# A state-space mixer and a channel mixer on one core: xn turned by VectorE and DMAs, LN2 to x1n rebuilt, a new order on four engines

## Chip, core and metric

One NeuronCore of a Trainium2 chip runs the kernel. The metric is the device time in microseconds; the median of several runs counts. Engine names in rows: PE is TensorE (PEld its weight loads), DVE is VectorE, ACT is ScalarE, POOL is GpSimd, SP is SyncE (SPq its DMA issues).

## The reference

x is (2, 4096, 512) in float32; D_HIDDEN is 128. LN is a layer norm over the 512 channels without weights.

```python
def attn(x):                                # x is LN(x)
    delta = softplus(x @ Wdelta + bdelta)
    A_bar_log = delta * -softplus(A)
    B_bar = delta * (x @ Wb + bb)
    A_log_cum = clip(cumsum(A_bar_log, axis=1), -20.0, 20.0)
    A_log_cum_shifted = concatenate([0, A_log_cum[:, :-1]])
    h = exp(A_log_cum) * cumsum(B_bar * exp(-A_log_cum_shifted), axis=1)
    return h @ Wc + bc + x @ Wd + bd

def ffn(x):                                 # x is LN(x)
    xr = mu_r * x + (1.0 - mu_r) * x_prev   # x_prev: one token back
    xk = mu_k * x + (1.0 - mu_k) * x_prev
    return sigmoid(xr @ W_r.T) * (square(relu(xk @ W_k.T)) @ W_v.T)

x = x + LN(attn(LN(x)))
out = x + LN(ffn(LN(x)))
```

## The kernel before

Work goes by tiles of 512 tokens, 16 in all (`NT`), the two batches alternating (`par`). A tile is four blocks (`tb`) of 128 tokens, and the 512 channels are four chunks (`c`). Every float32 product is made of three float32r matmuls, hi x hi, hi x lo, lo x hi (`three`, L222 to L226): each operand is rounded into a hi part, mostly by ScalarE, and VectorE subtracts to get the lo part.

For one tile: LN1 gives xn (statistics on VectorE in `norm_stats`, scales on GpSimd in `scales`, the normalisation on ScalarE). TensorE transposes xn block by block into PSUM (`t1`, L272); ScalarE rounds it into xT_hi (`xT_hi_block`, L427) and VectorE makes xT_lo (`xT_lo_block`, L609). `proj` makes z and b. From z ScalarE and VectorE make softplus, the decays and the recurrence (`softplus_clamp`, `log_decay`, `recurrence`), which end in h_hi and h_lo (L642, L645). `att_x` and `att_h` add x Wd and h Wc; `ln2_stats` adds the bias and takes statistics, ScalarE normalises in place (`u2_block`), GpSimd adds x (`x1_add`, L866). `ln3_stats` and `x1n_block` (L681, VectorE) make x1n, TensorE transposes it (`t2`, L284), ScalarE copies it to x1T, moved by one column (`x1T_block`). `scale_prev` (ScalarE, L457) and `mix` (VectorE, L657) make the mixed input, once for k and once for r, `mix_round` and `mix_rest` its hi and lo parts. `k_product`, then relu and square (`k_square` on ScalarE, `k_lo` on VectorE, L649 and L651), `r_product` with `sigmoid` (ScalarE), `v_product`, `gate` (VectorE, L689), the last normalisation (`u4_block`) and the last sum on GpSimd (`y_add`).

The order is written out by hand, a program per engine; `run` (L158) calls `first`, `step(1)`, a hardware loop of two steps, two more steps and `last`. TensorE in step t does the projections of tile t, the k product of tile u = t - 1, the attention of tile t with the xn transposes of tile t + 1 between its blocks, the r product of u with the x1n transposes of t in it, and the v product of u:

```python
proj(t, (w_done, 4 * t - 7), (w_done, 4 * t - 6))
k_product(u)
att(t, t1_next=more)
r_product(u, 0); r_product(u, 1); r_product(u, 2)
t2(t, 0, more); t2(t, 1, more)
r_product(u, 3)
t2(t, 2, more); t2(t, 3, more)
for tb in V_ORDER:
    v_product(u, tb)
```

Each engine waits for semaphores and runs its own list in order, so that what stands behind a waiting instruction waits too. PSUM has eight banks: two for k and r, z and b (used again for attention and v), two more for those, and two (`tr`) for the transposes. SP issues in each step the load of the next x of the same parity, once x1 no longer needs the old one, and the store of the tile before.

Of the kernel before, what the change touches and what calls it, by code (L numbers as in the profile page):

```python
# [5 lines left out]
ALU = mybir.AluOpType  # L6
# [6 lines left out]
TB = TILE // P  # L13
EPS = 1e-5
# [4 lines left out]
def state_space_mixer_and_channel_mixer(nc, x_in, vectors, bc, bd, w_delta, w_b, w_c, w_d, w_r, w_k, w_v, out):  # L19

# [9 lines left out]
    with ExitStack() as ctx:  # L43
# [25 lines left out]
        x1n = sb("x1n", [P, TB, DM])  # L69
        x1T = sb("x1T", [P, CH, TILE + 1])  # L70
# [4 lines left out]
        mixf = sb("mixf", [P, CH, TILE])  # L75
        soft = sb("soft", [P, TILE])
        delta = sb("delta", [P, TILE])
        bbar = sb("bbar", [P, TILE])
        cum = sb("cum", [P, TILE + 1])
        h_hi, h_lo = sb("h_hi", [P, TILE], F32R), sb("h_lo", [P, TILE], F32R)  # L80

        smalls = sb("smalls", [P, 4 * 2 * 6 + 4 * TB * 5 + 3 * TB + 2 * CH + 2 + 2 * NB + NB * CH])
# [15 lines left out]
        mhalf, epsilon, minus1 = small(TB), small(TB), small(TB)  # L98
        nmu = small(2 * CH)
# [11 lines left out]
        av_bank = [bank("av0"), bank("av1"), z_bank, b_bank]  # L111
        tr_bank = [bank("tr0"), bank("tr1")]

        def att_bank(t, tb):

            return kr_bank[tb - 2] if isinstance(t, int) and t == 0 and tb >= 2 else av_bank[tb]

        def t1_bank(t, tb):

            return kr_bank[tb - 2] if isinstance(t, int) and t == 0 and tb >= 2 else tr_bank[tb % 2]  # L120
# [15 lines left out]
        delta_done, a_done, cum_done, cumc_done = sem("delta_done"), sem("a_done"), sem("cum_done"), sem("cum_carried")  # L136
# [16 lines left out]
        def run(eng, first, step, last):  # L153


            first()
            step(1, 1, 0, True)
            with eng.Fori(1, NT // 2 - 1) as i:  # L158
                step(2 * i, 0, i, True)
                step(2 * i + 1, 1, i, True)  # L160
            step(NT - 2, 0, NT // 2 - 1, eng is not nc.sync)
            step(NT - 1, 1, NT // 2 - 1, False)
            last()


        WEIGHTS = [(w_delta, x1n[:, 0, :]), (w_b, x1n[:, 1, :]), (w_d, x1[:, 0, :, :]), (w_c, x1n[:, 2, :]),
                   (bc, x1n[:, 3, :]), (bd, relu[:, 0, :]), (w_k, x1[:, 1, :, :]), (w_r, sig[:, :, :]), (w_v, mixf[:, :, :])]
# [5 lines left out]
        V_ORDER = [2, 3, 0, 1]  # L173

        def gated(u, tb):

            return (xn if isinstance(u, int) and u == NT - 1 else sig)[:, tb, :]

        @block.sync
        def _(sp):  # L180
# [6 lines left out]

            for tb in range(TB):
                sp.dma_start(x[:, 0, tb, :], x_d[:, tb, :]).then_inc(s_x0[tb], 16)
# [7 lines left out]
            def step(t, par, j, more):  # L197
                if more:

                    sp.wait_ge(x1_done, 4 * t + 4)  # L200
                    load_x(par, (j + 1) * TB)

                sp.wait_ge(y_done, 4 * t)
                sp.dma_start(out_d[:, bass.ds((j + par - 1) * TB + (1 - par) * T // P, TB), :],
                             x1[:, 1 - par, :, :]).then_inc(s_stored[1 - par], 16)

# [3 lines left out]

            run(sp, first, step, lambda: None)

            for n, tb in enumerate(V_ORDER):
                sp.wait_ge(y_done, 4 * NT - 3 + n)
                sp.dma_start(out_d[:, NT * TB - TB + tb, :], x1[:, 1, tb, :]).then_inc(s_stored[1], 16)
# [4 lines left out]
        def _(pe):  # L220
            def three(dst, pairs, first=True, last=True):

# [9 lines left out]
            def proj(t, z_free, b_free):  # L232
                pe.wait_ge(xlo_done, 4 * t + 4)

                if z_free is not None:
                    pe.wait_ge(*z_free)
                three(z_bank[:, :], [(wdelta_hi[:, c, :], wdelta_lo[:, c, :], xT_hi[:, c, :], xT_lo[:, c, :])
                                     for c in range(CH)]).then_inc(z_ready, 1)
                if b_free is not None:
                    pe.wait_ge(*b_free)  # L240
# [3 lines left out]
            def att_x(t, tb):  # L244
                if tb == 0 and (not isinstance(t, int) or t >= 2):
                    pe.wait_ge(w_done, 4 * t - 4)
                three(att_bank(t, tb)[:, :], [(cols(xT_hi, c, tb), cols(xT_lo, c, tb), wd_hi[:, c, :], wd_lo[:, c, :])
                                              for c in range(CH)], last=False)

            def att_h(t, tb):  # L250
# [3 lines left out]
                three(att_bank(t, tb)[:, :], [(h_hi[:, hs], h_lo[:, hs], wc_hi[:, :], wc_lo[:, :])],  # L254
                      first=False).then_inc(att_ready, 1)

            def att(t, t1_next):

                for tb in range(TB):
                    att_x(t, tb)  # L260
                    att_h(t, tb)
                    if t1_next:
                        t1(t + 1, tb)

            def t1(t, tb, after_t2=True):
                pe.wait_ge(xn_done, 4 * t + tb + 1)
                if tb >= 2 and t1_bank(t, tb) is tr_bank[tb % 2]:
                    pe.wait_ge(xlo_done, 4 * t + tb - 1)
                elif after_t2:
                    pe.wait_ge(evac_done, 4 * (t - 2) + 3 + tb)  # L270
# [4 lines left out]
            def t2(t, tb, after_t1):  # L275
# [30 lines left out]
            def v_product(u, tb, after_att=True):  # L306
                if tb == V_ORDER[0]:
# [3 lines left out]
                if not after_att:  # L311
                    pe.wait_ge(w_done, 4 * u - 3 + V_ORDER.index(tb))
                three(av_bank[tb][:, :], [(cols(ka_hi, f, tb), cols(ka_lo, f, tb), wv_hi[:, f, :], wv_lo[:, f, :])
                                              for f in range(CH)]).then_inc(v_ready, 1)

            def first():
                pe.wait_ge(s_ident, 2)
                for tb in range(TB):
                    t1(0, tb, after_t2=False)
                pe.wait_ge(s_wsplit, 2)  # L320
                proj(0, None, None)
# [8 lines left out]
                t1(1, 0, after_t2=False)  # L330
                t1(1, 1, after_t2=False)
# [4 lines left out]
                proj(1, (delta_done, 1), (bbar_done, 1))  # L336
                t2(0, 0, after_t1=True)
                t2(0, 1, after_t1=True)
                pe.wait_ge(summed, 4)
                att_x(1, 0)  # L340
                t2(0, 2, after_t1=True)
                t2(0, 3, after_t1=True)
                att_x(1, 1)

            def step(t, par, j, more):
                u = t - 1
                if isinstance(t, int) and t == 1:
                    pe.wait_ge(s_kr_split, 1)
# [5 lines left out]
                    t1(t + 1, 0)  # L354
# [599 lines left out]
```

## Time and profile before

| | us |
|---|---|
| runs: median (lowest to highest, 3 runs) | 959.62 (959.04 to 960.17) |
| profiled execution: span on the core | 957.2 |
| TensorE busy | 918.3 (96%) |
| VectorE busy | 772.8 (81%) |
| ScalarE busy | 549.1 (57%) |
| GpSimd busy | 338.1 (35%) |

The profiled execution's span of 957.2 us is 2.4 us under the median of the runs; what lies around the span (start and end of the execution) is not in it. Busy time is the union of an engine's instructions; matmuls are pipelined, so two that lie 0.23 us apart are each shown with some 0.4 us. Releasers (after "<-") are inferred from semaphores.

### The profile page before, as it was taken

The numbers are of one execution on the slowest core, as the hardware profiler recorded it, in microseconds if no ns is written. First come the engines' busy times: TensorE is split into PE (matmuls) and PEld (weight loads), VectorE is DVE, ScalarE is ACT, GpSimd is POOL, SyncE is SP. The second block draws the span as 40 slices with busy tenths as digits, with TensorE's granted clock in tenths as the row PEclk, the third lists the DMA queues.
The fourth block names the chain that finished last, engine by engine and source line by source line (L and its number), as shares of the span: only waits on it lengthen the run. The fifth ranks groups of instructions, "written<-read, shape, count | busy, mean of one in ns | idle before, by whom it ended". The sixth has DMA issues, their size and how long they took to land.

```text
span 957.2 us, 12735 instructions
## 1 busy us (share of the span) xinstructions
PE 918.3 (96%) x4160; PEld 744.4 (78%) x4160; DVE 772.8 (81%) x1387; ACT 549.1 (57%) x881; POOL 338.1 (35%) x532
## 2 busy tenths in 40 slices
PE   5669999999999999999999999999999999999995
PEld 4547788888888888888888888888888888888884
DVE  6879797896969879696997969789696978969673
ACT  4446574655656556575655657465565646555533
POOL 2541344423244442334433233442323444232404
PEclk9899999999999999999999999999999999999999
DMA  8010111101111011111101111110111101001002
GB/s 318 1 44 1 45 45 40 43 7 44 44 44 44 3 43 42 44 44 44 44 0 44 44 44 44 44 44 0 44 44 44 44 27 46 16 2 44 1 1 88
DMA packets 18455, 39.35 MB, mean 41 GB/s; under 512 B 896, under 2 KB 896, under 8 KB 17920
## 3 DMA queue, kind: packets, MB, share of 16 engines
q1 hardware_dynamic: 18432, 39.07, 10.9%
q8 instruction: 12, 0.20, 0.1%
q14 instruction: 11, 0.09, 0.0%
HBM read 22.29 MB, written 16.78 MB: 41 GB/s over the span
## 4 chain that ended last, share of the span: by engine, by line
PE 89%; DVE 6%; POOL 2%; DVEq 1%; ACT 1%; issue 1%; DMA 0%; SPq 0%; POOLq 0%; ACTq 0%
PE kr L225 12%; PE kr L224 12%; PE kr L226 12%; PE av L224 6%; PE av L225 6%; PE av L226 6%; PE zb L224 5%; PE zb L226 5%; PE zb L225 5%; PE bb L225 5%; PE bb L226 5%; PE bb L224 4%; PE tr L284 3%; PE tr L272 3%; DVEq L595 1%; DVE x1n L681 1%
## 5 line engine op out<-in xcount | busy, mean ns | idle before, releaser
L842 POOL TENSOR_TENSOR smalls<-smalls 128x2 f32<-128x2 f32 (+2 forms) x116 | 39.5, 341 | 524.1 <-DVE smalls L596 524.1
L594 DVE BATCH_NORM_STATS2 smalls<-x 128x6 f32<-128x512 f32 x192 | 130.9, 682 | 25.3 <-POOL x L866 20.2
L657 DVE SCALAR_TENSOR_TENSOR mixf<-x1T,vecs,mixf 128x512 f32<-128x512 f32 x128 | 91.6, 746 | 48.6 <-ACT mixf L457 48.6
L464 ACT CAST mix_hi<-mixf 128x512 fp32r<-128x512 f32 x124 | 71.8, 616 | 69.4 <-DVE mixf L657 69.3
L224 PE MATMUL kr<-mix_hi,wk_hi 128*128 128x512 f32 x256 | 101.7, 397 | 3.6 <-issue 3.6
L225 PE MATMUL kr<-mix_lo,wk_hi 128*128 128x512 f32 x256 | 102.7, 401 | 0.0
L226 PE MATMUL kr<-mix_hi,wk_lo 128*128 128x512 f32 x256 | 101.1, 395 | 0.0
L224 PE MATMUL kr<-wr_hi,mix_hi 128*128 128x512 f32 x240 | 98.2, 409 | 0.0
L226 PE MATMUL kr<-wr_hi,mix_lo 128*128 128x512 f32 x240 | 95.5, 398 | 0.0
L225 PE MATMUL kr<-wr_lo,mix_hi 128*128 128x512 f32 x240 | 95.4, 397 | 0.0
L662 DVE TENSOR_TENSOR mix_lo<-mixf,mix_hi 128x512 fp32r<-128x512 f32 x124 | 83.8, 679 | 14.1 <-ACT mix_hi L464 14.0
L844 POOL TENSOR_TENSOR smalls<-smalls 128x2 f32<-128x2 f32 (+2 forms) x116 | 91.1, 785 | 9.1
L866 POOL TENSOR_TENSOR x<-x 128x512 f32<-128x512 f32 x64 | 84.8, 1345 | 23.0 <-ACT x L412 22.9
L877 POOL TENSOR_TENSOR x<-x,sig 128x512 f32<-128x512 f32 x60 | 77.8, 1316 | 32.0 <-ACT sig L412 32.0
L457 ACT ACTIVATE mixf<-x1T,smalls 128x512 f32<-128x512 f32 x128 | 83.5, 712 | 0.7 <-ACT x1T L449 0.2
L427 ACT CAST xT_hi<-tr 128x512 fp32r<-128x512 f32 x62 | 36.0, 586 | 82.3 <-PE tr L272 82.3
L681 DVE TENSOR_SCALAR x1n<-x,smalls 128x512 f32<-128x512 f32 x64 | 47.4, 783 | 35.5 <-POOL smalls L844 35.5
L439 ACT ACTIVATE sig<-kr 128x512 f32<-128x512 f32 x60 | 35.6, 593 | 57.4 <-PE kr L226 57.2
L407 ACT ACTIVATE relu<-kr 128x512 f32<-128x512 f32 x64 | 38.0, 594 | 49.1 <-PE kr L226 35.5
L596 DVE BATCH_NORM_AGGREGATE smalls<-smalls 128x2 f32<-128x6 f32 x256 | 46.6, 182 | 23.7 <-issue 0.5
L412 ACT ACTIVATE x<-x,smalls 128x512 f32<-128x512 f32 x64 | 48.6, 807 | 26.8 <-POOL smalls L850 26.8
L224 PEld LDWEIGHTS kr<-mix_hi,wk_hi 128*128 128x128 f32 x256 | 48.4, 189 | 16.4 <-issue 4.0
(176 smaller groups left out, 2373.0 us busy)
## 6 DMA issues: line engine op xcount, KB each, us to landing
x<-in_x_dram SPq DMA_DIRECT2D x15, 1024.0 KB, 5.0
out_dram<-x SPq DMA_DIRECT2D x15, 1024.0 KB, 4.3
x<-in_x_dram SPq DMA_DIRECT2D x4, 256.0 KB, 3.4
x<-in_w_d_dram SPq DMA_DIRECT2D x1, 1024.0 KB, 6.5
x<-in_w_k_dram SPq DMA_DIRECT2D x1, 1024.0 KB, 11.3
sig<-in_w_r_dram SPq DMA_DIRECT2D x1, 1024.0 KB, 13.2
mixf<-in_w_v_dram SPq DMA_DIRECT2D x1, 1024.0 KB, 15.2
out_dram<-x SPq DMA_DIRECT2D x4, 256.0 KB, 2.0
```

Source lines behind the costliest of these rows:

```text
L224: pe.matmul(dst, a_hi, b_hi, start=first and n == 0, stop=False)
L225: pe.matmul(dst, a_hi, b_lo, start=False, stop=False)
L226: mm = pe.matmul(dst, a_lo, b_hi, start=False, stop=last and n == len(pairs) - 1)
L457: nc.scalar.mul(mixf[:, c, :], x1T[:, c, 0:TILE], (nmu_r if for_r else nmu_k)[:, c:c + 1]).then_inc(prev_done, 1)
L464: nc.scalar.copy(mix_hi[:, c, :], mixf[:, c, :]).then_inc(mixhi_done, 1)
L594: v.bn_stats(stats[:, kind, tb % 2, :], in_ap).then_inc(bn, 1)
L657: v.scalar_tensor_tensor(mixf[:, c, :], x1T[:, c, 1:], mu, mixf[:, c, :], ALU.mult, ALU.add).then_inc(mixf_done, 1)
L662: v.tensor_tensor(lo[:, c, :], mixf[:, c, :], hi[:, c, :].bitcast(F32), ALU.subtract).then_inc(mix_split, 1)
L681: v.tensor_scalar(x1n[:, tb, :], x1[:, par, tb, :], mv[:, 2, tb, 0:1], rstd[:, 2, tb:tb + 1], ALU.subtract, ALU.mult).then_inc(x1n_done, 1)
L844: g.tensor_tensor(rstd[:, kind, s], vare[:, kind, s], mhalf[:, 0:blocks], ALU.pow).then_inc(rs[kind], 1)
L866: g.tensor_tensor(x1[:, par, tb, :], x1[:, par, tb, :], x[:, par, tb, :], ALU.add).then_inc(x1_done, 1)
L877: g.tensor_tensor(x1[:, par, tb, :], x1[:, par, tb, :], sig[:, tb, :], ALU.add).then_inc(y_done, 1)
```

## The change

**xn.** From tile 2 on TensorE no longer transposes xn. VectorE turns it in place in one instruction, by squares of 32x32 (`turn_xn`); SP then moves the 16 groups of squares to their places in a new tile xTs with 16 DMAs (`move_xT`); ScalarE and VectorE read xTs where they read PSUM before. Tiles 0 and 1 still go through TensorE. The two `tr` banks become banks of attention and v; x1n's transposes take the banks of z and b.

**LN2 to x1n.** ScalarE's normalisation in place and GpSimd's addition of x become one operation on VectorE, x1 = x1 * rstd + x (`att_add`); the mean that this leaves out is a number per token, which LN3 doesn't see, and is put back at the end through `shift`. x1n is made by ScalarE in place of VectorE. x1T has no moved column: the mixed input is one column longer instead and its first column is made by a tiny operation (`mix_col0`).

**Smaller ones.** The decay's factor is applied with the clamp, which drops one multiply (`decay_steps`); bbar lies in cum; wv_lo is made by GpSimd; the v product takes its blocks in order of number; the squares stay on VectorE (`k_lo`). The order of VectorE, ScalarE, GpSimd and SP within a tile is written anew.

```diff
-        x1n = sb("x1n", [P, TB, DM])
-        x1T = sb("x1T", [P, CH, TILE + 1])
+        xTs = sb("xTs", [P, TB, CH, P])
+        x1n = sb("x1n", [P, 2, CH, TILE // 2])
+        x1T = sb("x1T", [P, 2, CH, TILE // 2])
...
+            def move_xT(t):
+                sp.wait_ge(xn_turned, t - 1)
+                sp.wait_ge(xlo_done, 4 * t)
...
+                turned = xn[:, :, :].rearrange("p b (c k) -> p (b c) k", c=CH)
+                moved = xTs[:, :, :, :].rearrange("p b c k -> p (b c) k")
+                for g in range(QUADS):
+                    for q in range(QUADS):
+                        sp.dma_start(moved[q * Q:(q + 1) * Q, :, g * Q:(g + 1) * Q],
+                                     turned[g * Q:(g + 1) * Q, :, q * Q:(q + 1) * Q]).then_inc(s_xT, 16)
...
+            def turn_xn(t):
+                dve.wait_ge(xn_done, 4 * t + 4)
+                xn_all = xn[:, :, :].rearrange("p b d -> p (b d)")
+                v.transpose(xn_all, xn_all).then_inc(xn_turned, 1)
...
             def xT_hi_block(t, tb):
-
-                act.wait_ge(t1_ready, 4 * t + tb + 1)
-                nc.scalar.copy(xT_hi[:, :, tb * P:(tb + 1) * P],
-                               t1_bank(t, tb)[:, :].rearrange("p (c k) -> p c k", c=CH)).then_inc(xhi_done, 1)
+                if after(t, 2):
+                    if tb == 0:
+                        act.wait_ge(s_xT, MOVED * (t - 1))
+                    act.wait_ge(att_ready, 4 * (t - 1) + tb + 1)
+                    source = xTs[:, tb, :, :]
+                else:
+                    act.wait_ge(t1_ready, 4 * t + tb + 1)
+                    source = t1_bank(t, tb)[:, :].rearrange("p (c k) -> p c k", c=CH)
+                nc.scalar.copy(xT_hi[:, :, tb * P:(tb + 1) * P], source).then_inc(xhi_done, 1)
...
+            def att_add(t, par, tb):
+                n = 4 * t + tb
+                if tb % 2 == 0:
+                    dve.wait_ge(rs[1], 2 * t + tb // 2 + 1)
+                v.scalar_tensor_tensor(x1[:, par, tb, :], x1[:, par, tb, :], rstd[:, 1, tb:tb + 1], x[:, par, tb, :],
+                                       ALU.mult, ALU.add).then_inc(x1_done, 1)
```

VectorE's step, the first half (before, it ran `k_lo(u, 0)`, `recurrence` with the split in it, `k_lo(u, 1)` and so on):

```diff
+                k_lo(u, 0)
+                recurrence(t, par)
+                mix(u, 1, 0)
+                mix(u, 1, 1)
+                k_lo(u, 1)
+                mix(u, 1, 2)
+                mix(u, 1, 3)
+                state_split(t, par)
+                k_lo(u, 2)
+                if more:
+                    turn_xn(t + 1)
+                att_sum(t, par, j, 0)
```

How the rows move. First VectorE in the last step, tile 15, from the recurrence on, before (L639 is the recurrence, L642 to L645 the split of h, L649 and L651 a k_lo, L657 the mixes):

```order
L639 SCALAR_TENSOR_TENSOR delta<-bbar,smalls,soft 128x512
L642 CAST h_hi<-delta 128x512
L643 COPY smalls<-delta 128x1
L645 TENSOR_TENSOR h_lo<-delta,h_hi 128x512
L649 TENSOR_TENSOR relu<-relu 128x512
L651 TENSOR_TENSOR ka_lo<-relu,ka_hi 128x512
L657 SCALAR_TENSOR_TENSOR mixf<-x1T,vecs,mixf 128x512 x2
L649 TENSOR_TENSOR relu<-relu 128x512
```

and with the change (L673 the recurrence, L703 the mixes, L678 to L681 the split, L685 and L687 a k_lo):

```order
L673 SCALAR_TENSOR_TENSOR delta<-cum,smalls,soft 128x512
L703 SCALAR_TENSOR_TENSOR mixf<-x1T,vecs,mixf 128x512 x2
L685 TENSOR_TENSOR relu<-relu 128x512
L687 TENSOR_TENSOR ka_lo<-relu,ka_hi 128x512
L703 SCALAR_TENSOR_TENSOR mixf<-x1T,vecs,mixf 128x512 x2
L678 CAST h_hi<-delta 128x512
L679 COPY smalls<-delta 128x1
L681 TENSOR_TENSOR h_lo<-delta,h_hi 128x512
L685 TENSOR_TENSOR relu<-relu 128x512
L687 TENSOR_TENSOR ka_lo<-relu,ka_hi 128x512
```

The split of h, which TensorE's h_hi and h_lo matmuls wait for, has moved behind four mixes and a second k_lo.

Then ScalarE in step 14, from the rounding of the r-mix on, before (L464 rounds the mix, L427 is xT_hi, L412 the normalisations of xn and x1, L439 the sigmoid and its table):

```order
L464 CAST mix_hi<-mixf 128x512 x2
L427 CAST xT_hi<-tr 128x4x128
L464 CAST mix_hi<-mixf 128x512 x2
L412 ACTIVATE xn<-x,smalls 128x512
L427 CAST xT_hi<-tr 128x4x128
L412 ACTIVATE xn<-x,smalls 128x512
L427 CAST xT_hi<-tr 128x4x128
L412 ACTIVATE x<-x,smalls 128x512 x2
L427 CAST xT_hi<-tr 128x4x128
L439 ACT_TABLE_LOAD
L439 ACTIVATE sig<-kr 128x512
L412 ACTIVATE x<-x,smalls 128x512 x2
```

and with the change (L479 rounds the mix, L465 is the sigmoid, L449 xT_hi from xTs, L429 here x1n):

```order
L479 CAST mix_hi<-mixf 128x512 x4
L465 ACT_TABLE_LOAD
L465 ACTIVATE sig<-kr 128x512
L449 CAST xT_hi<-xTs 128x4x128
L429 ACTIVATE x1n<-x,smalls 128x4x128
L449 CAST xT_hi<-xTs 128x4x128
L429 ACTIVATE x1n<-x,smalls 128x4x128
L465 ACTIVATE sig<-kr 128x512
L449 CAST xT_hi<-xTs 128x4x128 x2
```

xT_hi stands behind the first sigmoid, and x1n's blocks and the second sigmoid stand behind xT_hi.

Last SP in the loop's second step, before (L182 the load of x, L204 the store; ISA and REGISTER_ALU rows hold a wait or an address):

```order
L204 DMA out_dram<-x 128x4x512
L200 ISA
L182 ISA
L182 DMA x<-in_x_dram 128x4x512
L204 ISA
L204 DMA out_dram<-x 128x4x512
```

and with the change (L188 the store, L199 the moves, L181 the load):

```order
L188 DMA out_dram<-x 128x4x512
L192 ISA
L199 DMA xTs<-xn 32x16x32 x16
L220 REGISTER_ALU
L181 ISA
L181 DMA x<-in_x_dram 128x4x512
```

The moves stand between the store and the load of x.

## Rows read from the trace of the kernel before

**Rows 1.** The page, busy us, share of the span and instructions of each engine.
```profile
PE 918.3 (96%) x4160; PEld 744.4 (78%) x4160; DVE 772.8 (81%) x1387; ACT 549.1 (57%) x881; POOL 338.1 (35%) x532
```

**Rows 2.** Two stages: start:end, length, busy us by engine (instructions), clock, DMA share, GB/s.
```profile
0.00:20.00 20.00, 9.44 (x35) 7.61 (x36) 12.83 (x30) 8.25 (x13) 4.23 (x14) 1.00 0.92 347
348.89:405.52 56.63, 56.63 (x261) 46.08 (x260) 47.05 (x86) 33.96 (x55) 20.29 (x33) 1.00 0.10 37
```

**Rows 3.** TensorE in order of time, one tile: start us, length us, what.
```profile
348.90 0.39 PE L224 MATMUL zb<-xT_hi,wdelta_hi 128*128 128x512 f32 x1
...
368.39 0.39 PE L224 MATMUL av<-wc_hi,h_hi 128*128 128x512 f32 x1
...
380.87 0.60 PE L272 MATMUL tr<-ident,xn 128*128 128x128 f32 x4
381.22 0.48 PE L224 MATMUL kr<-wr_hi,mix_hi 128*128 128x512 f32 x1
381.54 0.39 PE L225 MATMUL kr<-wr_lo,mix_hi 128*128 128x512 f32 x1
...
389.73 1.03 PE L284 MATMUL tr<-ident,x1n 128*128 128x128 f32 x8
...
405.52 0.39 PE L224 MATMUL zb<-xT_hi,wdelta_hi 128*128 128x512 f32 x1
```

**Rows 4.** VectorE in order of time, the same tile.
```profile
352.36 0.75 DVE L614 TENSOR_SCALAR soft<-zb,vecs 128x512 f32<-128x512 f32 x1 [0.36 <-issue]
...
357.21 0.83 DVE L621 TENSOR_SCALAR soft<-delta,smalls 128x512 f32<-128x512 f32 x1
...
364.64 0.69 DVE L645 TENSOR_TENSOR h_lo<-delta,h_hi 128x512 fp32r<-128x512 f32 x1
...
366.58 1.41 DVE L657 SCALAR_TENSOR_TENSOR mixf<-x1T,vecs,mixf 128x512 f32<-128x512 f32 x2
367.91 0.68 DVE L649 TENSOR_TENSOR relu<-relu 128x512 f32<-128x512 f32 x1
...
369.24 1.41 DVE L657 SCALAR_TENSOR_TENSOR mixf<-x1T,vecs,mixf 128x512 f32<-128x512 f32 x2
```

**Rows 5.** Groups of VectorE: what, count | busy us, mean ns | idle before.
```profile
L657 DVE SCALAR_TENSOR_TENSOR mixf<-x1T,vecs,mixf 128x512 f32<-128x512 f32 x128 | 91.6, 746 | 48.6 <-ACT mixf L457 48.6
L681 DVE TENSOR_SCALAR x1n<-x,smalls 128x512 f32<-128x512 f32 x64 | 47.4, 783 | 35.5 <-POOL smalls L844 35.5
L639 DVE TENSOR_TENSOR_SCAN delta<-bbar,smalls,soft 128x512 f32<-128x512 f32 x16 | 20.5, 1279 | 0.1
L741 DVE TENSOR_TENSOR wv_lo<-mixf,wv_hi 128x2048 fp32r<-128x2048 f32 x1 | 2.3, 2258 | 0.0
L701 DVE CAST wd_hi<-x 128x2048 fp32r<-128x2048 f32 x1 | 1.2, 1217 | 0.0
```

**Rows 6.** ScalarE: two rows in time, then two groups of the whole run.
```profile
384.35 1.28 ACT L439 ACT_TABLE_LOAD   x1 [2.26 <-PE kr L226]
385.64 0.60 ACT L439 ACTIVATE sig<-kr 128x512 f32<-128x512 f32 x1
...
L412 ACT ACTIVATE x<-x,smalls 128x512 f32<-128x512 f32 x64 | 48.6, 807 | 26.8 <-POOL smalls L850 26.8
L427 ACT CAST xT_hi<-tr 128x512 fp32r<-128x512 f32 x62 | 36.0, 586 | 82.3 <-PE tr L272 82.3
```

**Rows 7.** DMA: SP's first issues, the queue, and a store's time to landing.
```profile
0.74 1.81 SPq L189 DMA_DIRECT2D x<-in_x_dram  x4
...
q1 hardware_dynamic: 18432, 39.07, 10.9%
...
out_dram<-x SPq DMA_DIRECT2D x4, 256.0 KB, 2.0
```

**Rows 8.** The end: TensorE's last matmul and VectorE's last gate.
```profile
946.94 0.39 PE L226 MATMUL av<-wv_hi,ka_lo 128*128 128x512 f32 x1
...
949.98 0.68 DVE L689 TENSOR_TENSOR xn<-av,xn 128x512 f32<-128x512 f32 x1
```

More of the change, by code:

```diff
@@ L171, in state_space_mixer_and_channel_mixer, with after, x1n_tokens, x1T_tokens @@
         CONSTANTS = 8
-        V_ORDER = [2, 3, 0, 1]
+        def after(t, n):
+            return not isinstance(t, int) or t >= n
         def gated(u, tb):
             return (xn if isinstance(u, int) and u == NT - 1 else sig)[:, tb, :]
+        def x1n_tokens(tb):
+            return x1n[:, tb // 2, :, tb % 2 * P:(tb % 2 + 1) * P]
+        def x1T_tokens(tb):
+            return x1T[:, tb // 2, :, tb % 2 * P:(tb % 2 + 1) * P]
         @block.sync
@@ L209, in first, with store, load, step @@
                 load_x(0, TB)
+            def store(t, par, j):
+                sp.wait_ge(y_done, 4 * t - 4)
+                store_y(par, (j - 1) * TB)
+            def load(t, par, j):
+                sp.wait_ge(x1_done, 4 * t + 4)
+                load_x(par, (j + 1) * TB)
+            def step(t, par, j, more):
+                if after(t, 2):
+                    store(t, par, j)
+                if more:
+                    move_xT(t + 1)
+                if not (isinstance(t, int) and t >= NT - 2):
+                    load(t, par, j)
             run(sp, first, step, lambda: None)
-            for n, tb in enumerate(V_ORDER):
-                sp.wait_ge(y_done, 4 * NT - 3 + n)
+            sp.wait_ge(y_done, 4 * NT - 4)
+            store_y(0, (NT // 2 - 1) * TB)
+            for tb in range(TB):
+                sp.wait_ge(y_done, 4 * NT - 3 + tb)
                 sp.dma_start(out_d[:, NT * TB - TB + tb, :], x1[:, 1, tb, :]).then_inc(s_stored[1], 16)
@@ L244, in att_x @@
             def att_x(t, tb):
-                if tb == 0 and (not isinstance(t, int) or t >= 2):
+                if tb == 0 and after(t, 2):
                     pe.wait_ge(w_done, 4 * t - 4)
-                three(att_bank(t, tb)[:, :], [(cols(xT_hi, c, tb), cols(xT_lo, c, tb), wd_hi[:, c, :], wd_lo[:, c, :])
-                                              for c in range(CH)], last=False)
+                three(av_bank[tb][:, :], [(cols(xT_hi, c, tb), cols(xT_lo, c, tb), wd_hi[:, c, :], wd_lo[:, c, :])
+                                          for c in range(CH)], last=False)
             def att_h(t, tb):
@@ L346, in step @@
                 u = t - 1
-                if isinstance(t, int) and t == 1:
-                    pe.wait_ge(s_kr_split, 1)
+                if after(t, 2):
+                    proj(t)
+                    k_product(u)
+                    att_x(t, 0)
+                    att_h(t, 0)
+                    att_x(t, 1)
+                    att_h(t, 1)
+                    att_x(t, 2)
+                    att_h(t, 2)
+                    att_x(t, 3)
+                    att_h(t, 3)
+                if not (after(t, 2)):
+                    pe.wait_ge(s_krv_split, TB)
                     k_product(u)
@@ L769, in step @@
-                if not isinstance(t, int) or t > 1:
-                    log_decay(t, par)
+                    ln1_stats(t + 1, 1 - par, j + par, 0)
+                    ln1_stats(t + 1, 1 - par, j + par, 1)
+                    ln1_stats(t + 1, 1 - par, j + par, 2)
+                if after(t, 2):
+                    decay_sum(t, par)
+                    decay_steps(t)
+                if more:
+                    ln1_stats(t + 1, 1 - par, j + par, 3)
+                if after(t, 2):
+                    input_term(t)
@@ L812, in last @@
+                mix_lo_part(t, 0, 2)
+                gate_stats(u, 2)
+                gate(u, 3)
+                mix_lo_part(t, 0, 3)
+                gate_stats(u, 3)
             def last():
                 u = NT - 1
+                mix_col0(u, 1, 1)
                 for c in range(CH):
```

652 lines of the change are left out of this document (346 added, 306 removed).

## Prediction

> **What bounds the kernel now.** The page's busy line comes first: TensorE is busy 96% of the 957.2 us span, VectorE 81%, ScalarE 57%, GpSimd 35% [rows 1]. The table by stage shows where that average hides something: in the tile from 348.89 to 405.52 TensorE is busy for all 56.63 us at full clock while VectorE has 47.05 us of work, so only TensorE's work sets the pace [rows 2]. Tiles 2 to 14 repeat with this period. A tile's clock here starts at its first projection matmul (348.90; the next tile's is at 405.52) [rows 3]. TensorE does 228 long matmuls per tile and 32 transposes, 16 of xn (L272) and 16 of x1n (L284).
>
> **What a turned xn saves.** The four transposes of one block start at 380.87, the next matmul at 381.22, the one after at 381.54, where undisturbed ones lie 0.234 us apart (56.63 us less the transposes, over 228) [rows 3]. So a block costs 0.35 + 0.32 - 0.234 = 0.44 us. Tiles 0 and 1 keep their transposes; tiles 2 to 15 lose 14 x 4 blocks: 56 x 0.44 = **24.5 us**, all of it on the path as long as TensorE waits for nothing new. The period would fall from 56.63 to 54.9 us.
>
> **The order on VectorE before the state.** TensorE needs h_lo at 368.39, 19.49 us into the tile [rows 3]. Before, VectorE clamps at 352.36 and ends h_lo at 364.64 + 0.69 = 365.33 [rows 4], so 3.06 us are to spare. Between these two the change puts one more k_lo and four mixes and drops one multiply. Two mixes take 367.91 - 366.58 = 1.33 us, a k_lo 369.24 - 367.91 = 1.33, the multiply 0.83 [rows 4]: 12.97 + 2.66 + 1.33 - 0.8 = 16.2 us. With the clamp at 3.5 us as before, h_lo ends at 19.7. The 3.06 us are used up and TensorE waits 0.2 to 0.3 us; 0.25 x 14 = **+3.5 us**. Bounds: nothing (the clamp a little earlier), and 1 us per tile, 14 us, if the last gate of the tile before, with its statistics, ends late. Queued behind this split are k_lo(2), the turn and the four att_sums; TensorE's attention blocks wait for the split, the moves for the turn.
>
> **VectorE's load.** Added: the turn of 128x2048, four att_adds of the scalar_tensor_tensor kind at 0.75 us and three or four tiny operations (0.6 us). Removed: four x1n at 0.78 and the multiply [rows 4, 5]. No row shows a turn. By a 2048-wide cast it takes 1.2 us, by the 2048-wide subtraction 2.26, by four scans 4 x 1.28 = 5.1 [rows 5]; I take the subtraction, the nearest for size and element rate. Sum: 47.05 + 2.26 + 3.0 + 0.6 - 3.1 - 0.8 = 49.0 of 54.9 us [rows 2]. It fits, with about 6 us of idle. Before and after, VectorE must wait for ScalarE's scaled x1T before the k-mix (48.6 us in total in the row of L657 [rows 5], some 3 us per tile); that idle time is what absorbs a slower turn. At 5.1 us x1n would come late by some tenths, up to 0.5 us per tile, 7 us.
>
> **ScalarE and GpSimd.** ScalarE exchanges four normalisations (L412, 0.81 us [rows 6]) for four of x1n: nothing, its 34 us [rows 2] hide under TensorE. GpSimd loses its x1 additions and gains only short products: nothing, as it had 36 us idle. The squares are on VectorE before and after: nothing.
>
> **The moves.** This is the unknown. Each tile SP issues 16 DMAs of 32 partitions x 16 pieces of 128 bytes: 8192 pieces, 512 for each of 16 DMA engines. They cannot start before the turn: 19.7 + 1.33 (k_lo) + 2.26 = 23.3 us into the tile. On SP they stand behind the store of tile t-2, long since released, and ahead of the next x load, which waits for x1 in any case. Four issues take 1.81 us [rows 7], so the sixteenth is out 16 x 0.45 = 7.2 us later, at 30.5; a 256 KB transfer lands 2.0 us after its issue [rows 7]. If the pieces are cheap, xT is there at 32.5.
> Who waits: ScalarE, in xT_hi(t+1,0), with x1n(0), xT_hi(1), x1n(1) and sigmoid(1) queued behind it. Before, x1n's transposes begin at 389.73, or 40.83 us [rows 3]; less 1.75 plus 0.25 that is 39.3, and the last product of r follows 0.9 later and needs sigmoid(1). ScalarE comes to xT_hi(0) at about 35.5: the first r product ends at 33.6, then 1.28 table load and 0.60 sigmoid [rows 6]. Starting at M it needs two copies at 0.5 (0.59 each, overlapping), two x1n at 0.8 and a sigmoid, 3.15 us, before 40.2 [rows 6]. So M may be **37.0**: 13.7 us after the turn, less 2.0 for landing, is 11.7 us for 512 pieces, 22.9 ns each. Break-even with the kernel before needs another 1.65 us per tile: 26 ns.
> What is a piece's price? The row of q1 gives 0.109 x 16 x 957.2 / 18432 = 90.6 ns per packet, nearly all of 2 KB [rows 7]. Upper bound: a packet costs that whatever its size, 46.4 us per tile. Lower bound: by bytes, a sixteenth, 5.7 ns, 2.9 us. In the first 20 us the engines are 92% busy at 347 GB/s [rows 2]: they were moving bytes at the pace of their bandwidth, so most of the 90.6 ns is bytes. I take 15 ns, 7.7 us, the length of the issues: no wait.
> The Trainium skill (DMA: Bandwidth & Descriptors, Specifications) wants at least 512 bytes per transfer for line rate. If a piece cost what 512 bytes do, a quarter of our packet's 22.6 ns, xT would land at 36.9, just inside 37.0: the sum would be the same, with nothing to spare. The same page (Why small descriptors are slow) exempts transfers from SBUF to SBUF, as these are; no row here shows one.
>
> **Head and tail.** Before, the last matmul starts at 946.94, but VectorE gates that block only at 949.98 [rows 8], since it had waited for the older tile's normalisation. In the new order that wait is gone: **-2 us** (0 to -2.6). In the head wv_lo, 2.26 us [rows 5], leaves VectorE, and x1n leaves it for ScalarE; against it tile 1's state split comes 4.0 us later in VectorE's order (the k_lo and mixes above) while TensorE waits for it. I take 0, within 3 us either way.
>
> **Sum.** 957.2 - 24.5 + 3.5 - 2 = 934.2. The profiled span stands 2.4 us under the median of the runs (959.62): **936.6 us**.
>
> **Rivals.**
> 1. *The moves are late (slower).* Pieces over 26 ns make every one of 14 tiles wait on TensorE more than it saves. At 30 ns: 23.3 + 15.4 + 2.0 = 40.7, 3.7 us late, 52 us in all: 988. At 90.6 ns: 71.7, 34.7 late, 486 us: 1420. For it: nothing in this profile moves small pieces, and the page's 512 byte rule lands at the edge. Against: bytes, not packets, filled the queue above. The Trainium skill (VectorE: DVE Perf Modes, The three transpose paths) warns of a plain copy with transposing strides, 19 times slower than the crossbar where the innermost destination stride is large; here the innermost 128 bytes are contiguous, so I give it no more than this rival's chance. 0.17.
> 2. *VectorE's chain decides.* h_lo comes 1 us late in each tile, or the turn costs 5.1 us: +10.5 (14 in place of 3.5) or +7 us, both 17.5: 944 to 954. For it: margin used up. Against: 6 us of idle. 0.13.
> 3. *Gain and stalls cancel within 0.2%* (1.7 us of stall per tile from 1 and 2 together): 958 to 961. 0.03.
>
> **How the numbers follow.** Forecast, 929 to 944: chance 0.67 (no stall at h_lo gives 933, a better head 930). With rival 2, faster is 0.80; same 0.03; slower 0.17. 0.2%, about 2 us, is what a measurement can tell. Range 929 to 962: it leaves out most of rival 1 (0.15) and 0.04 below.
>
> **What would show it.** Right: a period near 55 us, 16 transposes per tile; h_lo of VectorE releasing TensorE's first wc matmul with waits of tenths; xT_hi waiting for a DMA under 1.5 us; q1 with 114688 more packets at under 23 ns. Wrong: ScalarE's xT_hi waiting many us for the DMA to xTs and TensorE's x1n transposes waiting for ScalarE (rival 1); TensorE waiting over 0.5 us per tile for h_lo (rival 2).

## The result and the profile after

The changed kernel takes **967.74 us** (median of 4 runs, 967.24 to 968.94), the kernel before 959.68 us in the same comparison (959.04 to 960.17). The ratio is 1.0084, 95% interval 1.0069 to 1.0098: slower by 0.84%, outside the forecast range of 929 to 962 us.

The page of the changed kernel: its busy line answers to [rows 1], the queue and the moves to [rows 7].

```profile
PE 903.2 (93%) x3936; PEld 723.0 (75%) x3936; DVE 808.2 (84%) x1448; ACT 538.5 (56%) x849; POOL 302.4 (31%) x478
...
q1 hardware_dynamic: 136704, 53.76, 21.3%
...
xTs<-xn SPq DMA_DIRECT2D x224, 64.0 KB, 2.3
```

TensorE has 224 instructions fewer and 15 us less busy time, as intended, but the span grew from 957.2 to 967.1 us: it now waits. Two tiles of the changed kernel in the table by stage (columns as in [rows 2]), from one first projection matmul to the next:

```profile
350.86:409.35 58.49, 56.73 (x245) 45.58 (x244) 49.97 (x90) 33.41 (x54) 17.80 (x29) 0.97 0.22 54
409.35:465.78 56.43, 55.18 (x246) 44.42 (x244) 49.65 (x90) 33.38 (x54) 17.77 (x29) 1.00 0.22 56
```

From the start of tile 2 at 123.00 to that of tile 15 at 867.21 there are 13 periods of 57.25 us on average; before it was 56.63, and 54.9 without waits was forecast. TensorE's waits (engine, line, what it waited for: us in total, times, longest):

```profile
PE av L245 <- DVE h_lo L681: 26.8, 16, 4.1
```

and where it stands in the tile that begins at 350.86, in order of time:

```profile
350.86 0.40 PE L245 MATMUL zb<-xT_hi,wdelta_hi 128*128 128x512 f32 x1
...
372.38 0.50 PE L245 MATMUL av<-wc_hi,h_hi 128*128 128x512 f32 x1 [1.76 <-DVE h_lo L681]
```

Apart from 0.30 us for an x1n in tile 2, it is the only place in tiles 2 to 14, and it comes in each; these 13 waits sum to 20.3 us. VectorE in the same stretch, with the rows that answer to [rows 4]:

```profile
352.12 1.59 DVE L707 TENSOR_TENSOR mix_lo<-mixf,mix_hi 128x512 fp32r<-128x512 f32 x1
...
355.29 0.75 DVE L647 TENSOR_SCALAR soft<-zb,vecs 128x512 f32<-128x512 f32 x1
...
359.42 2.38 DVE L655 TENSOR_TENSOR_SCAN cum<-delta,cum 128x512 f32<-128x512 f32 x1
...
371.64 0.69 DVE L681 TENSOR_TENSOR h_lo<-delta,h_hi 128x512 fp32r<-128x512 f32 x1
...
373.57 2.30 DVE L634 STREAM_TRANSPOSE xn<-xn 128x2048 f32<-128x2048 f32 x1
```

The reader is to see two durations. A mix_lo (the lo part of one chunk of the mixed input) takes 0.68 us elsewhere and 1.59 here; the cumulative scan takes 2.38 us, though the recurrence, also a 512-wide scan, has 1.28 [rows 5]. GpSimd in the same stretch:

```profile
350.53 2.64 POOL L963 TENSOR_TENSOR x<-x,sig 128x512 f32<-128x512 f32 x2 [0.93 <-ACT sig L429]
...
358.16 2.56 POOL L963 TENSOR_TENSOR x<-x,sig 128x512 f32<-128x512 f32 x2 [1.96 <-ACT sig L429]
```

Its additions of the output run from 350.53 to 353.17 and from 358.16 to 360.72. The mix_lo ends at 353.71, 0.54 us behind the first pair, and the scan at 361.80, 1.08 us behind the second, a little under what each needs alone. So each seems to have stood still until GpSimd was through; experiments 1, 5 and 6 test it. Statistics, gates and sums with a PSUM operand in the same stretches keep their length: the gate (L741) at 351.55 takes 0.66.

The Trainium skill (SBUF — State Buffer, Who interferes with whom) states this for "a DVE instruction with two SBUF inputs" beside a GpSimd instruction that reads SBUF: an exclusive lock on a shared port, held for the whole instruction. By that rule, the trace agrees.

The kernel before showed it too, in rows that the prediction did not weigh: the multiply by the decay's factor (L621) at 357.21 took 0.83 us [rows 4] while an addition ran to 357.75, and a pair of x1n took 2.09 us beside an addition but 1.00 without one. The multiply's row for the whole run (ns, shortest, median, longest) says that this was no single case:

```profile
L621 DVE TENSOR_SCALAR soft<-delta,smalls x16: 486/1014/1275, 21.9 to 864.7; 128x512 f32<-128x512 f32 x16
```

It takes 0.49 us in tiles 0, 1 and 15, where it starts with no addition running, and 0.82 to 1.27 in the 13 others, where it starts during one. Multiply and x1n read only one array and, beside it, one or two numbers per partition, so two array inputs are not needed for a collision. GpSimd's additions, in order of time:

```profile
355.22 2.53 POOL L877 TENSOR_TENSOR x<-x,sig 128x512 f32<-128x512 f32 x2 [0.93 <-ACT sig L412]
...
387.02 2.73 POOL L866 TENSOR_TENSOR x<-x 128x512 f32<-128x512 f32 x2 [0.55 <-ACT x L412]
```

and VectorE's x1n:

```profile
386.51 2.09 DVE L681 TENSOR_SCALAR x1n<-x,smalls 128x512 f32<-128x512 f32 x2 [1.10 <-POOL smalls L844]
...
391.85 1.00 DVE L681 TENSOR_SCALAR x1n<-x,smalls 128x512 f32<-128x512 f32 x2 [1.09 <-POOL smalls L844]
```

There its cumulative scan began at 358.21, just behind the addition, and took 1.29 us.

A second loss follows some of the waits. TensorE's stretch behind the wait of this tile (the last three columns are clock, DMA share and GB/s), and two matmuls in it:

```profile
372.38:376.00 3.62, 3.62 (x10) 2.88 (x11) 3.58 (x4) 1.72 (x4) 0.00 (x0) 0.60 0.00 0
...
373.69 0.63 PE L246 MATMUL av<-wd_lo,xT_hi 128*128 128x512 f32 x1
374.12 0.63 PE L247 MATMUL av<-wd_hi,xT_lo 128*128 128x512 f32 x1
```

Behind the wait of 1.76 us the granted clock averages 0.60 over 3.6 us, so most of that time was spent at the 1.2 GHz level, and matmuls start 0.43 us apart in place of 0.23. Only three of the 13 waits are followed by this, those that end at 372.38, at 601.61 (2.06 us) and at 716.53 (1.77 us); behind the other ten the clock stays 1.00. The length of the wait alone does not decide it, as two waits of 1.77 us show:

```profile
258.48 0.50 PE L245 MATMUL av<-wc_hi,h_hi 128*128 128x512 f32 x1 [1.77 <-DVE h_lo L681]
258.40:263.40 5.00, 4.92 (x21) 4.03 (x22) 4.97 (x7) 1.78 (x4) 0.00 (x0) 1.00 0.00 0
...
716.53 0.50 PE L245 MATMUL av<-wc_hi,h_hi 128*128 128x512 f32 x1 [1.77 <-DVE h_lo L681]
716.50:721.50 5.00, 4.97 (x15) 3.92 (x16) 4.97 (x6) 1.74 (x4) 0.00 (x0) 0.66 0.01 1
```

No run here shows what makes the difference. Waits of 20.3 us leave 13 x (57.25 - 54.9) - 20.3 = 10 us of the periods. The lower clock is about half of it: (1 - 0.66) x 5 = 1.7 us in each of three tiles, 5.1 us. Most of the rest, as an estimate, is that TensorE stops and starts again: in the tile from 409.35, at full clock, the matmul ahead of the wait of 1.25 us and the first behind it start 1.64 us apart and the next 0.33 later, 1.50 us more than two undisturbed distances of 0.234, so 0.25 us beyond the wait, 3.3 us for 13.

### The profile page after: what moved, and what is told of

It reads as the page before. It is cut to its first block, busy times and chain, and to the rows that moved or that the text cites. A ratio compares the mean times of both kernels' runs of the same rounds, so it can differ in the third digit from the quotient of the medians.

```text
span 967.1 us, 12452 instructions
## 1 busy us (share of the span) xinstructions
PE 903.2 (93%) x3936; PEld 723.0 (75%) x3936; DVE 808.2 (84%) x1448; ACT 538.5 (56%) x849; POOL 302.4 (31%) x478
## 4 chain that ended last, share of the span: by engine, by line
PE 39%; DVE 39%; DVEq 9%; issue 5%; POOL 4%; ACT 2%; DMA 0%; SPq 0%; POOLq 0%; ACTq 0%
PE av L245 9%; DVEq L620 8%; PE av L247 8%; PE av L246 8%; DVE mix_lo L707 5%; DVE mixf L703 5%; DVE cum L655 4%; PE kr L245 3%; PE kr L247 3%; PE kr L246 3%; DVE relu L685 2%; DVE smalls L621 2%; DVE x L726 2%; DVE delta L673 2%; POOL smalls L927 2%
## 5 line engine op out<-in xcount | busy, mean ns | idle before, releaser
L925 POOL TENSOR_TENSOR smalls<-smalls 128x2 f32<-128x2 f32 (+2 forms) x116 | 39.8, 343 | 583.5 <-DVE smalls L621 583.5
L703 DVE SCALAR_TENSOR_TENSOR mixf<-x1T,vecs,mixf 128x512 f32<-128x512 f32 x128 | 92.4, 753 | 62.9 <-ACT mixf L474 62.9
L245 PE MATMUL av<-wd_hi,xT_hi 128*128 128x512 f32 x256 | 103.2, 403 | 0.0
L246 PE MATMUL av<-wd_lo,xT_hi 128*128 128x512 f32 x256 | 102.7, 401 | 0.0
L245 PE MATMUL av<-wv_hi,ka_hi 128*128 128x512 f32 x256 | 102.3, 400 | 0.0
L247 PE MATMUL av<-wd_hi,xT_lo 128*128 128x512 f32 x256 | 102.2, 399 | 0.0
L247 PE MATMUL av<-wv_hi,ka_lo 128*128 128x512 f32 x256 | 101.0, 395 | 0.0
L246 PE MATMUL av<-wv_lo,ka_hi 128*128 128x512 f32 x256 | 101.0, 395 | 0.0
L927 POOL TENSOR_TENSOR smalls<-smalls 128x2 f32<-128x2 f32 (+2 forms) x116 | 97.0, 836 | 9.1
L707 DVE TENSOR_TENSOR mix_lo<-mixf,mix_hi 128x512 fp32r<-128x512 f32 x124 | 94.2, 782 | 0.0
L474 ACT ACTIVATE mixf<-x1T,smalls 128x512 f32<-128x512 f32 x128 | 88.2, 715 | 0.8
L429 ACT ACTIVATE sig<-sig,smalls 128x512 f32<-128x512 f32 x60 | 45.5, 805 | 64.1 <-POOL smalls L936 64.1
L479 ACT CAST mix_hi<-mixf 128x512 fp32r<-128x512 f32 x124 | 70.4, 614 | 1.7 <-DVE mixf L703 0.2
```

The lines of the kernel that those rows point to most:

```text
L245: pe.matmul(dst, a_hi, b_hi, start=first and n == 0, stop=False)
L246: pe.matmul(dst, a_hi, b_lo, start=False, stop=False)
L247: mm = pe.matmul(dst, a_lo, b_hi, start=False, stop=last and n == len(pairs) - 1)
L429: return nc.scalar.activation(out_ap, in_ap, ACT.Identity, bias=nmr[:, kind, tb:tb + 1], scale=rstd[:, kind, tb:tb + 1])
L474: nc.scalar.mul(mixf[:, c, 1:].rearrange("p (h k) -> p h k", h=2), x1T[:, :, c, :], (nmu_r if for_r else nmu_k)[:, c:c + 1]).then_inc(prev ...
L479: nc.scalar.copy(mix_hi[:, c, :], mixf[:, c, 0:TILE]).then_inc(mixhi_done, 1)
```

## The experiments

Theory A: GpSimd's additions hold up VectorE, h_lo is 2 us late. Theory B: the new place of the state split alone used up the margin. Theory C: the turn or the moves cost the time. "Before" in each comparison lay between 959.78 and 960.40 us.

**1. GpSimd's additions made tiny.**

```diff
-g.tensor_tensor(x1[:, par, tb, :], x1[:, par, tb, :], sig[:, tb, :], ALU.add)
+g.tensor_tensor(x1[:, par, tb, 0:1], x1[:, par, tb, 0:1], sig[:, tb, 0:1], ALU.add)
```

> The changed kernel, but GpSimd's y_add adds one column of each block instead of 512, so most of the last sum of the output is left out. Theory A (GpSimd's 128x512 additions hold up VectorE's instructions with two SBUF inputs: the cumulative scan at 2.37 us and the last mix_lo at 1.59 us): both fall to 1.28 and 0.68 us, h_lo comes 2.0 us earlier, TensorE's wait for it (1.76 us) shrinks to 0 to 0.3 us and the clock stays up: period 54.9 to 55.2, span 930 to 938 us. Theory B (the place of the state split behind four mixes and a k_lo used up the margin, whatever GpSimd does): the span stays within 3 us of 967.

Measured 937.41 us (936.18 to 941.15), ratio 0.9761 (0.9745 to 0.9777); the profiled span was 939.4. TensorE waits for h_lo in none of tiles 2 to 15. The scan's group row in this kernel:

```profile
L655 DVE TENSOR_TENSOR_SCAN cum<-delta,cum 128x512 f32<-128x512 f32 x16 | 20.6, 1286 | 1.7
```

The run leaves out 511 of 512 columns of the last sum. A holds: 30 us hang on GpSimd's additions. B as the sole cause falls.

**2. The state split first.**

```diff
                 recurrence(t, par)
+                state_split(t, par)
                 mix(u, 1, 0)
                 mix(u, 1, 1)
                 k_lo(u, 1)
                 mix(u, 1, 2)
                 mix(u, 1, 3)
-                state_split(t, par)
```

> The changed kernel, with the state split moved up to right behind the recurrence, ahead of four mixes and k_lo(1). Both theories expect h_lo 4.0 us earlier, 2.2 us before TensorE wants it, so no wait for it, and a period of 54.9 to 55.5 us: span 932 to 942 us, faster than both kernels. Theory A: scan still 2.37 us and mix_lo still 1.59 us, harmless. Theory C (the moves or the turn are what costs the time): the moves start no earlier, since the turn does not move, and the span stays above 955 us.

Measured 963.83 us (963.02 to 966.72), ratio 1.0041 (1.0028 to 1.0053): both theories missed. The wait at h_lo is gone from tiles 2 to 15, but another took its place:

```profile
PE zb L298 <- ACT x1n L429: 16.4, 14, 1.7
PE bb L298 <- ACT x1n L429: 4.5, 10, 0.6
```

The zb row is x1n of block 2, the bb row x1n of block 1. ScalarE in one tile, with xT_hi of block 0 and x1n of blocks 2 and 3, and a row of what it waited for in the whole run:

```profile
389.73 0.62 ACT L449 CAST xT_hi<-xTs 128x512 fp32r<-128x512 f32 x1 [1.96 <-DMA xTs<-xn]
...
396.47 1.52 ACT L429 ACTIVATE x1n<-x,smalls 128x512 f32<-128x512 f32 x2 [1.70 <-POOL smalls L938]
...
ACT xT_hi L449 <- DMA xTs<-xn: 24.5, 14, 2.0
```

The x1n of block 2 ends a chain from the clamp through scan, split, turn, sums and statistics on VectorE, then GpSimd's scales; ScalarE stands idle for it. The split's place does not shorten this chain, the contention lengthens it by the same 2 us. In this order it sets the pace. The x1n of block 1 has another cause: ScalarE's xT_hi of block 0, ahead of it, waits for the moves in all 14 tiles, where in the changed kernel it does so in two, for 2.1 us in all. So here the moves are late, if only a little.

GpSimd's part of the chain is longer than it need be: its four small products run from 393.08 to 396.44, 3.36 us, beside VectorE's instructions with two SBUF inputs, and the four before them take 1.52 (from 387.06). GpSimd may be held up in its turn; no run separates this.

**3. The moves left out.** SP issues none; xT_hi waits for the turn and copies the array as it is, which is then not xn.

```diff
-                        act.wait_ge(s_xT, MOVED * (t - 1))
+                        act.wait_ge(xn_turned, t - 1)
...
-                if more:
-                    move_xT(t + 1)
```

> The changed kernel without the 16 DMAs per tile; xT_hi waits for the turn instead and copies the array xTs, which then never changes after the weights: the move of the turned blocks is left out, all other work is done. Theories A and B: the moves cost nothing, span within 3 us of 967. Theory C (moves late, or their traffic in the way): TensorE's waits and the period shrink, span below 955 us.

Measured 968.87 us (966.32 to 969.33), ratio 1.0086 (1.0069 to 1.0103). The moves cost nothing here; that half of C falls.

**4. The kernel before with the late split.** Its recurrence is cut in two, and the split goes behind the four mixes.

```diff
                 k_lo(u, 1)
                 mix(u, 1, 0)
                 mix(u, 1, 1)
-                k_lo(u, 2)
                 mix(u, 1, 2)
                 mix(u, 1, 3)
+                state_split(t, par)
+                k_lo(u, 2)
                 k_lo(u, 3)
```

> The kernel before, with the state split moved down behind the four mixes and ahead of k_lo(2), 4.0 us later, as in the changed kernel. The margin there is 3.06 us, so by theory B (order alone) TensorE waits 0.9 us per tile: 14 x 0.9 = 13 us, span 968 to 973 us, as slow as the changed kernel. By theory A this order alone costs the same 13 us here, and the changed kernel's wait is longer (1.76 us) only because of GpSimd's additions; if the clock falls behind a wait of 0.9 us it is up to 10 us more.

Measured 974.52 us (971.98 to 975.68), ratio 1.0150 (1.0130 to 1.0171). The periods are 57.47 us in place of 56.63: 0.85 us per tile, where 4.0 less the margin of 3.06 gave 0.94. The margin was read rightly, and the split's place alone, without the saved transposes, does cost that.

**5. and 6. One collision at a time.** In 5 mix_lo(3) changes places with the statistics behind it:

```diff
                 gate(u, 3)
-                mix_lo_part(t, 0, 3)
                 gate_stats(u, 3)
+                mix_lo_part(t, 0, 3)
```

> The changed kernel with two instructions of VectorE exchanged: the last statistics of the gated block stand ahead of mix_lo(3), so that mix_lo(3) starts after GpSimd's additions of blocks 0 and 1 have ended. Theory A (a VectorE instruction with two SBUF inputs waits while GpSimd adds 128x512): mix_lo(3) takes 0.68 in place of 1.59 us, the clamp and h_lo come 0.9 us earlier, TensorE's wait of 1.25 to 2.06 us becomes 0.4 to 1.1 us: 14 x 0.9 = 13 us less, span 950 to 957 us. Theory B (order of the split alone): the exchange moves no work over the split, so the span stays within 3 us of 967.

Measured 955.26 us (953.21 to 955.86), ratio 0.9945 (0.9927 to 0.9962); in the profiled run this mix_lo takes 0.66 us. In 6 the scan's second input, which is not used, lies in PSUM, and TensorE's waits for that bank go by the scan's semaphore:

```diff
-v.tensor_tensor_scan(cum[:, 1:], delta[:, :], delta[:, :], cum[:, 0:1], ALU.add, ALU.bypass)
+v.tensor_tensor_scan(cum[:, 1:], delta[:, :], z_bank[:, :], cum[:, 0:1], ALU.add, ALU.bypass)
...
-                    pe.wait_ge(delta_done, t)
+                    pe.wait_ge(cum_done, t)
...
-                    pe.wait_ge(delta_done if tb == 0 else bbar_done, t + 1)
+                    pe.wait_ge(cum_done if tb == 0 else bbar_done, t + 1)
```

> The changed kernel, where the second input of the cumulative scan, which its operation (bypass) does not use, is the PSUM bank zb in place of delta, so that the scan has one SBUF input. Theory A: it takes about 1.3 in place of 2.37 us beside GpSimd's additions (if PSUM itself is no slower), h_lo comes 1.1 us earlier, TensorE's wait falls by 1.1 us per tile: 15 us, span 948 to 955 us. Rival (the scan is slow for another reason, such as its place behind a copy or memory banks): still 2.37 us and a span within 3 us of 967.

Measured 950.00 us (948.18 to 950.74), ratio 0.9887 (0.9870 to 0.9903). VectorE in this kernel, one tile:

```profile
347.89 1.59 DVE L707 TENSOR_TENSOR mix_lo<-mixf,mix_hi 128x512 fp32r<-128x512 f32 x1
...
355.19 1.28 DVE L655 TENSOR_TENSOR_SCAN cum<-delta,cum,zb 128x512 f32<-128x512 f32 x1
```

GpSimd in the same tile:

```profile
353.93 2.56 POOL L963 TENSOR_TENSOR x<-x,sig 128x512 f32<-128x512 f32 x2 [1.95 <-ACT sig L429]
```

The scan lies beside the additions (353.93 to 356.49) for its whole length and has its 1.28 us, while the mix_lo, still with two SBUF inputs, has 1.59. So it is the second SBUF input that matters, and not the scan's place in the order. The two are worth 12.5 and 17.7 us, where 13 and 15 were expected.

**7. Both together.**

> Both edits together. Theory A: 2.0 us per tile return, as in the run with tiny additions (937.4 us), though all the arithmetic is done: period 55.0 to 55.5, no wait at h_lo over 0.3 us, 935 to 941 us. Theory B: about 967.

Measured 944.15 us (940.74 to 945.12), ratio 0.9835 (0.9819 to 0.9852): 23.6 us under the changed kernel, with all its work done. The profiled run's periods are 54.7 to 55.5 us, with no wait at h_lo in tiles 2 to 15. The median lies 3 us above what was expected. A part shows in the last tile, where the exchanged mix_lo(3) holds up the k product by 2.6 us (1.4 in the changed kernel); the rest stays open.

**8. Both, and the state split first** (the diffs of 5, 6 and 2).

> Both edits and the state split right behind the recurrence. Without contention nothing waits at the split any more, and VectorE's chain to x1n ends as early as with both edits alone: 934 to 941 us, within 2 us of both edits alone. If instead the split's place has a cost of its own it is 5 us or more faster than both edits alone.

Measured 942.66 us (939.35 to 943.13), ratio 0.9806 (0.9784 to 0.9827). It was expected at 934 to 941. The interval overlaps that of 7: without the collisions the split's place has no cost that shows. Against run 2, the same order with the collisions, it is 21.2 us less: that is what the contention costs where the chain to x1n sets the pace.

**9. The turn left out,** with the moves, from the changed kernel.

```diff
-                        act.wait_ge(s_xT, MOVED * (t - 1))
+                        act.wait_ge(xn_done, 4 * t + 4)
...
-                if more:
-                    turn_xn(t + 1)
```

> The changed kernel without the turn on VectorE and without the moves: xT_hi copies the array xTs as the weights left it, so xn is not turned at all. Theory A (the tile's pace is set by h_lo, late through contention, and the turn stands behind h_lo in VectorE's order): the wait at h_lo stays, 2.3 us more idle time on VectorE, span within 3 us of 967. Rival (VectorE's load as a whole sets the pace): 2.3 us less per tile, 14 x 2 = 28 us, about 937.

Measured 963.71 us (960.55 to 964.59), ratio 1.0029 (1.0016 to 1.0041): 4 us less, a little more than expected, of which 123.0 - 119.6 = 3.4 lie ahead of tile 2. TensorE's wait at h_lo stays, with 25.9 us. The turn does not set the pace there.

**10. The turn left out where the chain to x1n sets the pace** (the diffs of 2 and 9).

> As the last, with the state split right behind the recurrence. In that order alone TensorE had waited 1.3 us per tile for ScalarE's x1n, at the end of a chain from the clamp through scan, turn and statistics on VectorE that contention had lengthened by 2.0 us. If that chain is the second limit, taking the turn out of it (2.3 us) ends this wait: 936 to 944 us in place of 964. If not, 961 to 967.

Measured 936.23 us (934.20 to 937.52), ratio 0.9740 (0.9725 to 0.9755): 27.6 us under run 2, within the 936 to 944 that were expected. The same 2.3 us of VectorE, with the moves, are worth 4 us in one order and 28 in the other. This supports the chain found in run 2, but the run leaves out the moves too, for which ScalarE waited there, so it does not price the turn by itself. That the chain is the larger part is argued from run 2's rows, where x1n of block 2 waits for GpSimd's scales and not for a move.

**11. Twice the DMAs, the same pieces,** in the kernel of run 7.

```diff
-sp.dma_start(moved[q * Q:(q + 1) * Q, :, g * Q:(g + 1) * Q],
-             turned[g * Q:(g + 1) * Q, :, q * Q:(q + 1) * Q])
+for h in range(2):
+    sp.dma_start(moved[q * Q:(q + 1) * Q, 8 * h:8 * h + 8, g * Q:(g + 1) * Q],
+                 turned[g * Q:(g + 1) * Q, 8 * h:8 * h + 8, q * Q:(q + 1) * Q])
```

> The kernel with both edits (944.15 us), each of the 16 moves of a tile cut into two of half the pieces: the same 8192 pieces in 32 DMAs. There the moves take 10.8 us from the end of the turn at 22.9 us into the tile, land 2.3 us later, at 35.5 to 36.0, and may land at 37.0. If SP's 0.63 to 0.67 us are a price of the DMA, the last leaves at 44, lands at 46.5, ScalarE waits and TensorE waits some 8 to 10 us per tile: 1055 to 1085 us. If they are a price of the pieces, a half costs 0.33 us and the time stays at 940 to 947. In between, at the 0.45 us of an issue in the kernel before, 37.3 and 39.6: 2.6 us late, 975 to 985.

Measured 1078.78 us (1076.79 to 1080.85), ratio 1.1236 (1.1219 to 1.1254). SP's queue in one tile:

```profile
412.29 20.96 SPq L200 DMA_DIRECT2D xTs<-xn  x32
```

What ScalarE and TensorE waited for in the whole run:

```profile
ACT xT_hi L450 <- DMA xTs<-xn: 137.4, 14, 12.0
...
PE zb L299 <- ACT x1n L430: 106.0, 14, 9.7
```

An issue costs 20.96 / 32 = 0.66 us with 256 pieces as with 512: a price of the DMA, not of the pieces. This is the prediction's rival 1 as it would have looked, and it shows how near it was: in the kernel of run 7 ScalarE begins xT_hi(0) at 35.35 us into the tile that starts at 398.66, when the last move has just landed, and waits for nothing (only in tiles 1 and 3 it waits, 0.87 and 0.17 us).

**12. The fastest.** The scan of run 6, the split of run 2, and the exchange of run 5 in all tiles but the last:

```diff
                 gate(u, 3)
+                if not more:
+                    mix_lo_part(t, 0, 3)
                 gate_stats(u, 3)
+                if more:
+                    mix_lo_part(t, 0, 3)
-                mix_lo_part(t, 0, 3)
```

> Candidate for the fastest: the scan with one SBUF input, mix_lo(3) behind the last gate's statistics except in the last tile (where the next thing TensorE does is the k product that waits for it: 2.6 us there against 1.4), and the state split right behind the recurrence. 1 us under both_split_first (942.66): 939 to 943 us, ratio to the kernel before 0.979 to 0.982.

Measured **938.97 us** (938.08 to 940.30, 5 runs), ratio 0.9774 (0.9761 to 0.9787): 2.3% under the kernel before. The 13 periods average 55.05 us. It was expected 1 us under run 8 and is 3.7 under it; the intervals of the two ratios overlap.

## Why the prediction was wrong

**Which step failed: "ScalarE and GpSimd ... nothing" and, with it, the 16.2 us of "the order on VectorE before the state".** Moved to other places of the tile, GpSimd's additions meet the scan and a mix_lo. Clamp to h_lo took 355.29 to 372.33, 17.0 us: the scan's extra 1.1 and a few tenths less elsewhere. The clamp itself came 4.43 us into the tile, not 3.5, behind the mix_lo of 1.59. So h_lo ended at 21.5 and not at 19.7 us, and +3.5 us should have been some 31: 20 of waits and 10 more behind them, half of that at the lower clock. That term is 27.5 us of the miss of 967.1 - 934.2 = 32.9.

**Head and tail.** The tail was to gain 2 us. From the start of the last tile to the end it takes 99.9 us in place of the forecast 96.9 (98.7 before): the new order gained at the last gate, but TensorE waits 1.42 us for mix_lo(3) ahead of the last k product and 1.73 for ScalarE's relu ahead of the last r product. In the kernel before TensorE waits at neither place. Tile 2 starts at 123.0, 2.4 us later than the terms gave (122.4 - 1.75 = 120.6): in tile 1 TensorE waits 2.10 us for h_lo, where it did not wait before, and that term was taken as 0. 27.5 + 3.0 + 2.4 makes the 32.9.

**The saving on TensorE was right.** Where nothing waits (run 12), the period is 55.05 us against the forecast 54.9.

**VectorE's load was nearly right, its meaning was not.** The turn takes 2.30 us (taken: 2.26), the tile 49.7 to 50.0 us of VectorE (taken: 49.0), of which 2 us are standstill: in run 12 a tile has 47.9. But the idle time of the tile lies behind x1n, and the two deadlines, h_lo and x1n, lie ahead of it. Slack is to be read at each hand-over, not as a sum: the first margin hid the second, which run 2 then ran into.

**The moves were right in result, and nearer to the edge than thought.** The added 118272 packets cost (0.213 x 967.1 - 0.109 x 957.2) x 16 / 118272 = 13.8 ns each (taken: 15), they land 2.3 us after their issue (2.0), and leaving them out changes nothing. But an issue costs 10.74 / 16 = 0.67 us and not 0.45, so in run 7 xT came at about 35.3 (22.9 + 10.1 + 2.3), not 32.5; run 11 puts the limit at about 35.5 (45.2 less 9.7 us of wait), not 37.0.

**The rivals.** Rival 2, VectorE's chain, was what happened, at the place it named, with 0.13. Its price, 17.5 us, came from a gate or a turn that is late; the cause was another and the price 2 us per tile and more, enough for the other sign. It was priced too low since a lock between two engines was in no case, although one row at hand, the multiply of 0.83 us, held one. It is the one that the change drops, so the 0.8 us that the sum took off for it was in part standstill too.

## What to carry to other kernels

Before an instruction is moved, lay VectorE's instructions with two SBUF inputs, and those that scale one SBUF array, as the multiply and x1n here, over GpSimd's 128x512 instructions, in the order before and the order after, and look for one duration far above the others of its shape: that is a collision, and a reorder moves it. A margin is read at every hand-over to the bottleneck, since a wait removed at the first shows the second. Where a VectorE operand is not used, or can lie in PSUM, the collision can be taken away without moving anything: here that was worth 17.7 us of 967.7.

## What the hardware showed that was not expected

- The scan beside GpSimd's 128x512 addition: 2.37 us with two SBUF inputs, 1.28 us with one of them in PSUM, in the same place.
- 16 issues of SP for moves between SBUF arrays: 0.67 us each; 32 of half the size: 0.66 us each; four loads from memory: 0.45 [rows 7].
- A piece of 128 bytes costs 13.8 ns of a DMA engine, the packets of the kernel before 90.6.
- VectorE turns 128x2048 fp32 in 2.30 us, with 32x32 blocks.
- Behind a wait of 1.76 us TensorE ran about 3 us at 0.43 us per matmul, and the clock fell so behind 3 of 13 waits of 1.25 to 2.06 us; of three waits of 1.77 us, one was followed by it and two were not.
